# A four-layer adapter chain on eight cores: piece 5 of the gate and up weights exact, a reordered chain, and three subtractions on GpSimd

### Which function is being tuned?

```python
def layer0(x):                                   # 512 -> 1376 -> 512
    gate = x @ W_gate.T + 0.5 * (x @ A_gate.T) @ B_gate.T
    up   = x @ W_up.T   + 0.5 * (x @ A_up.T) @ B_up.T
    act  = silu(gate) * up
    return act @ W_down.T + 0.5 * (act @ A_down.T) @ B_down.T     # rank 16
def layer1(x): return (x @ B1.T) @ A1.T                           # rank 16
def layer2(x): return x @ W2.T + 0.5 * (x @ A2) @ B2.T            # rank 32
def layer3(x): return x @ W3.T + bias + (x @ A3.T) @ B3.T         # rank 16
x = x + layer0(x); x = x + layer1(x); x = x + layer2(x); x = x + layer3(x)
```

### Which lines change?

Piece 5 joins the exact ones, so it is not split any more, and the pieces of layers 2 and 3 reuse other places of the split tile. The low parts of the gate and up adapter rows (`gu_b_lo`) are made by GpSimd in place of VectorE, between its gathers, whose waits on pieces 6 and 10 go and one on piece 2 comes. The orders of ScalarE, VectorE and TensorE are changed: the splits of the l2 and l3 adapter columns move back, pieces 18 and 19 are split in halves, and VectorE's copy of x for layer 3 comes ahead of piece 19. TensorE starts with 12 warming products in place of 20 and has 10 more around layer 1. Two gathered tables have their rows padded (320 and 1408 columns). Left out of the diff are the declarations, the renamed semaphore counts and the host's padding.

```diff
--- before.py
+++ after.py
@@ -46,18 +46,18 @@
+EXACT = C0 + [5]
 OVER = {11: 2, 12: 3, 13: 4, 14: 5, 15: 6, 16: 7, 17: 8, 18: 9, 19: 10}
...
-SPLIT = C1 + C2 + DOWN + W2 + W3
+SPLIT = [n for n in C1 if n not in EXACT] + C2 + DOWN + W2 + W3
 SPLIT_AT = {n: sum(PIECE_COLS[m] for m in SPLIT[:i]) for i, n in enumerate(SPLIT) if n not in W2 + W3}
 SPLIT_COLS = SPLIT_AT[15] + 1024
-SPLIT_AT |= {n: SPLIT_AT[C1[i]] for i, n in enumerate(W2 + W3)}
-UNITS = [(n, None) for n in C1 + C2 + DOWN[:4]] + [(n, i) for n in (15, 16, 17) for i in range(2)] + \
-    [(n, None) for n in W3]
+SPLIT_AT |= {n: 1024 * i for i, n in enumerate(W2 + W3)}
+UNITS = [(n, None) for n in SPLIT[:-5]] + [(n, i) for n in SPLIT[-5:] for i in range(2)]
 UNIT_N = {u: i + 1 for i, u in enumerate(UNITS)}
...
@@ -287,6 +291,12 @@
+            def gu_b_lo(c):
+                pool.wait_ge(b_hi, B_N[f"gu{c}"])
+                nc.gpsimd.tensor_tensor(
+                    gu_b_chunk(gu_b_rows, slice(GU_B_ROWS, ROWS), c), gu_b_chunk(gu_b_raw, slice(0, BLOCK), c),
+                    gu_b_chunk(gu_b_rows, slice(0, BLOCK), c).bitcast(F32), ALU.subtract).then_inc(gu_b_ready, 1)
             nc.gpsimd.memset(identity[:, :], 0.0).then_inc(identity_zeroed, 1)
@@ -294,12 +304,14 @@
             gather("l0_a", l0_a_raw[:, :])
+            pool.wait_ge(w_landed[2], 16)
             gather("gu_b", gu_b_raw[:, :])
-            pool.wait_ge(w_landed[6], 16)
+            gu_b_lo(0)
+            gu_b_lo(1)
             gather("down_b", w_raw[TAIL:P, TAIL_AT:TAIL_AT + HID])
-            pool.wait_ge(w_landed[10], 16)
             gather("l1_a", l1_a_raw[:, :])
             gather("l1_b", l1_b_raw[:, :])
+            gu_b_lo(2)
             gather("l2_a", l2_a_raw[:, :])
...
@@ -322,6 +334,10 @@
                 copy(dst, src).then_inc(b_hi, 1)
+            def gu_b_hi(c):
+                both = slice(0, GU_B_ROWS)
+                b_hi_rows(gathered["gu_b"], gu_b_chunk(gu_b_rows, both, c), gu_b_chunk(gu_b_raw, both, c))
@@ -346,27 +362,23 @@
             copy(x_hl[:, 0, :], x_raw(0, KT)).then_inc(x_hi, 1)
-            unit_hi(5, None)
             act.wait_ge(low_done, LOW_N["gu"])
...
                                      scale=gu_scale[w]).then_inc(t_hi, 1)
-            b_hi_rows(gathered["gu_b"], gu_b_chunk(gu_b_rows, slice(0, GU_B_ROWS), 0),
-                      gu_b_chunk(gu_b_raw, slice(0, GU_B_ROWS), 0))
             unit_hi(6, None)
-            b_hi_rows(gathered["gu_b"], gu_b_chunk(gu_b_rows, slice(0, GU_B_ROWS), 1),
-                      gu_b_chunk(gu_b_raw, slice(0, GU_B_ROWS), 1))
+            gu_b_hi(0)
             unit_hi(7, None)
+            gu_b_hi(1)
+            unit_hi(8, None)
             silu(0)
-            b_hi_rows(gathered["gu_b"], gu_b_chunk(gu_b_rows, slice(0, GU_B_ROWS), 2),
-                      gu_b_chunk(gu_b_raw, slice(0, GU_B_ROWS), 2))
-            unit_hi(8, None)
+            gu_b_hi(2)
             a_hi("l0_a", down_a_cols, l0_a_raw[:, GU_A:GU_A + (FT - 1) * RANK], RANK)
+            unit_hi(9, None)
             act_hi_part(0, CHUNK_TILES[0])
-            unit_hi(9, None)
+            unit_hi(10, None)
             silu(1)
-            unit_hi(10, None)
             act_hi_part(1, CHUNK_TILES[1])
@@ -380,38 +392,39 @@
             b_hi_rows(gathered["l1_b"], l1_b_rows[:, :], l1_b_raw[:, :])
-            a_hi("l2_a", l2_a_cols, l2_a_raw[:, :], RANK2)
-            a_hi("l3_a", l3_a_cols, l3_a_raw[:, :], RANK)
             unit_hi(15, 0)
             unit_hi(15, 1)
+            a_hi("l2_a", l2_a_cols, l2_a_raw[:, :], RANK2)
             unit_hi(16, 0)
+            unit_hi(16, 1)
             x_copy("down", 0)
-            act.wait_ge(x0_transposed, 1)
-            copy(x0_raw[:, tile(0, 2)], banks[:, X1_T[0], 0:HALF]).then_inc(x0_ready, 1)
-            act.wait_ge(x0_transposed, 2)
-            copy(x0_raw[:, tile(2, 2)], banks[:, X1_T[1], 0:HALF]).then_inc(x0_ready, 1)
-            unit_hi(16, 1)
+            for h in range(2):
+                act.wait_ge(x0_transposed, h + 1)
+                copy(x0_raw[:, tile(2 * h, 2)], banks[:, X1_T[h], 0:HALF]).then_inc(x0_ready, 1)
+            unit_hi(17, 0)
             act.wait_ge(low_done, LOW_N["l1"])
             copy(t_l1[:, :], low("l1", slice(0, ROWS))).then_inc(t_hi, 1)
-            unit_hi(17, 0)
+            unit_hi(17, 1)
             for h in range(2):
...
                 x_hi_half(X1_T[h], 2 * h)
-            unit_hi(17, 1)
             b_hi_rows(l2_b_landed, l2_b_rows[0:ROWS, :], l2_b_raw[:, :])
...
             copy(t_l2[ROWS:P, :], t_l2[0:BLOCK, :]).then_inc(t_hi, 1)
-            unit_hi(18, None)
+            a_hi("l3_a", l3_a_cols, l3_a_raw[:, :], RANK)
+            unit_hi(18, 0)
+            unit_hi(18, 1)
             x_copy("l2", 0)
+            unit_hi(19, 0)
             act.wait_ge(x2_transposed, 1)
             x_hi_half(X3_T[0], 0)
-            b_hi_rows(gathered["l3_b"], l3_b_rows[:, :], l3_b_raw[:, :])
-            unit_hi(19, None)
+            unit_hi(19, 1)
             act.wait_ge(x2_transposed, 2)
             x_hi_half(X3_T[1], 2)
+            b_hi_rows(gathered["l3_b"], l3_b_rows[:, :], l3_b_raw[:, :])
             act.wait_ge(low_done, LOW_N["l3"])
...
@@ -476,63 +484,60 @@
             a_copies("l0_a", gu_a_cols, l0_a_raw[:, 0:GU_A])
-            unit_lo(5, None)
+            mid = slice(BLOCK, 2 * BLOCK)
             dve.wait_ge(t_hi, T_HI_N["up"])
             for w in range(2):
-                mid = slice(BLOCK, 2 * BLOCK)
                 nc.vector.scalar_tensor_tensor(
...
                     scalar=gu_scale[w][mid, :], op0=ALU.mult, op1=ALU.subtract).then_inc(t_ready, 1)
-            gu_b_lo(0)
             unit_lo(6, None)
-            gu_b_lo(1)
             unit_lo(7, None)
+            unit_lo(8, None)
             product(0)
-            gu_b_lo(2)
-            unit_lo(8, None)
             a_lo("down", down_a_cols, l0_a_raw[:, GU_A:GU_A + (FT - 1) * RANK], RANK)
+            unit_lo(9, None)
             act_lo_part(0, CHUNK_TILES[0])
-            unit_lo(9, None)
+            unit_lo(10, None)
             product(1)
-            unit_lo(10, None)
             act_lo_part(1, CHUNK_TILES[1])
...
             unit_lo(13, None)
+            a_copies("l1_a", l1_a_cols, l1_a_raw[:, :])
             unit_lo(14, None)
-            a_copies("l1_a", l1_a_cols, l1_a_raw[:, :])
             dve.wait_ge(b_hi, B_N["l1"])
             lo(l1_b_rows[2 * BLOCK:ROWS, :], l1_b_raw[0:BLOCK, :], l1_b_rows[0:BLOCK, :]).then_inc(b_ready, 1)
-            a_lo("l2", l2_a_cols, l2_a_raw[:, :], RANK2)
-            a_lo("l3", l3_a_cols, l3_a_raw[:, :], RANK)
             unit_lo(15, 0)
             unit_lo(15, 1)
+            a_lo("l2", l2_a_cols, l2_a_raw[:, :], RANK2)
             unit_lo(16, 0)
+            unit_lo(16, 1)
             x_copy("down")
-            unit_lo(16, 1)
-            mid = slice(BLOCK, 2 * BLOCK)
+            unit_lo(17, 0)
             dve.wait_ge(t_hi, T_HI_N["l1"])
             lo(t_l1[mid, :], low("l1", mid), t_l1[mid, :]).then_inc(t_ready, 1)
-            unit_lo(17, 0)
+            unit_lo(17, 1)
             for h in range(2):
                 x_lo_half(X_N["x1"][h], X1_T[h], 2 * h)
-            unit_lo(17, 1)
             dve.wait_ge(b_hi, B_N["l2"])
...
                 scalar=L2_SCALE, op0=ALU.mult, op1=ALU.subtract).then_inc(t_ready, 1)
-            unit_lo(18, None)
+            a_lo("l3", l3_a_cols, l3_a_raw[:, :], RANK)
+            unit_lo(18, 0)
+            unit_lo(18, 1)
             x_lo_half(X_N["x2"][0], X3_T[0], 0)
+            x_copy("l2")
+            unit_lo(19, 0)
+            x_lo_half(X_N["x2"][1], X3_T[1], 2)
+            unit_lo(19, 1)
             dve.wait_ge(b_hi, B_N["l3"])
...
                l3_b_rows[2 * BLOCK:ROWS + 1, :]).then_inc(b_ready, 1)
-            unit_lo(19, None)
-            x_copy("l2")
-            x_lo_half(X_N["x2"][1], X3_T[1], 2)
             dve.wait_ge(t_hi, T_HI_N["l3"] - 1)
@@ -562,9 +567,9 @@
                 else:
-                    k, w = n - 1, raw_piece(n)
-                    mm(gate_bank(0), x_raw(k), w[:, 0:HID])
-                    last = mm(up_bank(0), x_raw(k), w[:, HID:2 * HID])
+                    c, k, w = (0, n - 1, raw_piece(n)) if n in C0 else (1, n - C1[0], raw_piece(n))
+                    mm(gate_bank(c), x_raw(k), w[:, 0:HID], start=(k == 0))
+                    last = mm(up_bank(c), x_raw(k), w[:, HID:2 * HID], start=(k == 0))
                 last.then_inc(exact_used, 1)
...
@@ -613,13 +618,13 @@
             def pair(n, w_part, x, i=None, halves=BOTH):
-                u = (n, None) if (n, None) in UNIT_N else (n, i)
-                if w_part:
-                    pe.wait_ge(w_lo, UNIT_N[u])
-                else:
-                    pe.wait_ge(w_hi, UNIT_N[u])
                 source, first = (act_hl, DOWN[0]) if n in DOWN else (x_hl, W2[0] if n in W2 else W3[0])
                 for j in (range(2) if i is None else (i,)):
```

(58 more changed lines are left out.)

### Where does the old version spend its time?

The page is one execution under the profiler, slowest core; times in us unless marked ns, Lnnn a source line. Parts: engine busy times, 40 slices in busy tenths (PEclk is TensorE's granted clock), DMA queues, the critical chain, the costliest instruction groups (busy, mean ns, idle before and its releaser), DMA issues.

```text
span 65.2 us, 782 instructions; the slowest of 8 cores (62.9 to 65.2 us)
## 1 busy us (share of the span) xinstructions
PE 53.1 (81%) x289; PEld 41.2 (63%) x289; DVE 34.0 (52%) x53; ACT 30.4 (47%) x54; POOL 12.6 (19%) x14
## 2 busy tenths in 40 slices
PE   2999979907996999999899999896559999609940
PEld 2996343204654755899798798475259999409830
DVE  2020120010389999999847849782278733692120
ACT  2600300000599399785367591842649363902320
POOL 4018200000180003889884000000000000000000
PEclk9999999999999999999999999999965557999998
DMA  0995899999999999999999999500000000000003
GB/s 0 233 264 152 291 335 283 299 239 369 347 370 324 356 315 331 349 341 304 276 320 250 260 333 302 205 20 0 0 0 0 10 5 0 0 0 0 0 32 129
DMA packets 3939, 12.46 MB, mean 191 GB/s; under 512 B 664, under 2 KB 920, under 8 KB 3936
## 3 DMA queue, kind: packets, MB, share of 16 engines
q1 hardware_dynamic: 3392, 11.27, 55.0%
q0 software_dynamic: 400, 1.14, 6.8%
q10 hardware_dynamic: 144, 0.01, 0.2%
HBM read 12.16 MB, written 0.26 MB: 190 GB/s over the span
## 4 chain that ended last, share of the span: by engine, by line
DMA 35%; PE 22%; issue 13%; POOL 9%; ACT 6%; SPq 5%; DVE 4%; POOLq 2%
DMA w_raw<-gu 21%; PE banks L544 20%; DMA l_a_raw<-l_a,index 14%; SPq L266 5%; ACT w_hl L310 3%; POOL l_b_raw L285 3%; POOL l_a_raw L285 3%; DVE w_hl L425 3%; POOL w_raw L285 2%; POOLq L111 2%; PE banks L639 2%; ACT l_b_rows L310 1%; ACT x_raw L310 1%; ACT out_nat L310 1%; DVE x_nat L465 1%
## 5 line engine op out<-in xcount | busy, mean ns | idle before, releaser
L425 DVE TENSOR_TENSOR w_hl<-w_raw,w_hl 128x1024 fp32r<-128x1024 f32 (+2 forms) x18 | 19.5, 1091 | 10.4 <-ACT w_hl L310 9.9
L544 PE MATMUL banks<-w_hl,x_hl 128*128 128x256 f32 (+2 forms) x96 | 21.2, 359 | 0.9 <-ACT w_hl L310 0.8
L310 ACT ACTIVATE w_hl<-w_raw 128x1024 fp32r<-128x1024 f32 (+2 forms) x18 | 16.8, 942 | 8.5 <-DMA w_raw<-gu 8.4
L544 PEld LDWEIGHTS banks<-w_hl,x_hl 128*128 128x128 f32 x96 | 16.1, 217 | 3.2 <-DVE w_hl L425 1.3
L544 PE MATMUL banks<-w_raw 128*128 128x512 f32 x16 | 8.5, 659 | 2.6 <-DMA w_raw<-gu 2.6
L544 PE MATMUL banks<-w_hl,act_hl 128*128 128x256 f32 x60 | 9.2, 295 | 0.4 <-ACT w_hl L310 0.3
L544 PEld LDWEIGHTS banks<-w_hl,act_hl 128*128 128x128 f32 x60 | 7.7, 189 | 1.8 <-ACT w_hl L310 0.9
L285 POOL DMA_INDIRECT l_a_raw<-l_a,index x4 | 6.3, 1584 | 10.0 <-DMA w_raw<-gu 6.2
L544 PEld LDWEIGHTS banks<-w_raw 128*128 128x128 f32 x16 | 2.9, 206 | 7.0 <-DMA w_raw<-gu 4.4
L544 PE MATMUL banks<-warm 128*128 128x256 f32 x20 | 4.6, 423 | 1.2 <-DVE warm L467 1.2
L544 PEld LDWEIGHTS banks<-warm 128*128 128x128 f32 x20 | 4.3, 328 | 1.2 <-DVE warm L467 1.2
(11 more groups left out here) (65 smaller groups left out, 51.0 us busy)
## 6 DMA issues: line engine op xcount, KB each, us to landing
w_raw<-gu SPq DMA_DIRECT2D x7, 512.0 KB, 12.8
w_raw<-down_pairs SPq DMA_DIRECT2D x5, 512.0 KB, 16.1
w_raw<-l_w SPq DMA_DIRECT2D x4, 512.0 KB, 14.2
w_raw<-gu SPq DMA_DIRECT2D x2, 704.0 KB, 17.4
w_raw<-piece SPq DMA_DIRECT2D x1, 448.0 KB, 5.9
w_raw<-piece SPq DMA_DIRECT2D x1, 320.0 KB, 3.1
out<-out_nat SPq DMA_DIRECT2D x2, 128.0 KB, 1.7
w_raw<-down_tail SPq DMA_DIRECT2D x1, 192.0 KB
```

The lines of the kernel that those rows point to most:

```text
L310: return nc.scalar.activation(dst, src, ACT.Copy)
L425: return nc.vector.tensor_tensor(dst, src, hi.bitcast(F32), ALU.subtract)
L544: return nc.tensor.matmul(dst, stationary, moving, start=start, stop=True, skip_group_check=True)
```

### How fast was the old version?

| | before |
|---|---|
| median of 3 runs | 68.24 us (67.81 to 68.51) |
| profiled execution, time | 67.42 us |
| profiled execution, span of the slowest core (7) | 65.2 us |
| spans of the eight cores | 62.9 to 65.2 us |
| mean granted TensorE clock by core | 0.945 to 0.973 of full speed |
| busy: PE, DVE, ACT, POOL | 53.1, 34.0, 30.4, 12.6 us |
| HBM read | 12.16 MB |

### What was expected?

The prediction took the weight stream to bound the kernel until about 42 us, then a dependent chain of TensorE with ScalarE and VectorE copies. Sum: 68.24 - 0.8 - 2.0 + 0.3 - 1.4 = 64.3 us, range 62.3 to 66.9 us.

### Faster or slower?

The kernel now needs 8.3% less time.

The changed kernel takes 62.74 us (median of 4, 61.89 to 62.78) beside 68.38 us (67.81 to 68.83) of the kernel before: ratio 0.9175 with a 95% interval of 0.9021 to 0.933, written below as 0.9175 (0.9021 to 0.933). The profiled execution took 62.72 us; its slowest core, 5, has a span of 60.6 us.

The account below looks back on a forecast made before the run.

Parts of the forecast that it names:

- The end of layer 0: Layer 0's end: moving the l3 adapter copy after layer 2 and the l2 one behind piece 15 saves 0.8 us.
- The early part: Before layer 0's end: exact piece 5 and GpSimd's subtractions free engines, but pieces arrive at the stream's pace; counted zero.
- The strongest way to the other side: Layer 0: slow GpSimd subtractions delay the l2 gather and ScalarE, the clock falls anyway; 69.3 us, slower by over 1% at 0.07.
- The clock at layer 1: Around layer 1: ten warming matmuls hold TensorE's clock on most cores; 2.0 us gained, less 0.3 us for matmuls in the way.
- The 0.3 us for products that stand in the way: Around layer 1: the ten warming matmuls themselves delay TensorE's work, a loss of 0.3 us.
- The copy of x ahead of layer 3: Before layer 3: VectorE's copy of x's second half goes ahead of piece 19's low part, units halved; saves 1.4 us.

### Why the forecast came out: right in direction and range, wrong in most of its terms

The kernel was forecast at 64.3 us, within 62.3 to 66.9 us, and took 62.74 us, from 68.38 us; the gain was 5.6 us and not 4.0 us. The main cause is the chain of short steps from the last piece of the down projection (piece 15) on: with only that part changed the kernel took 63.01 us, ratio 0.9279 (0.9173 to 0.9386), beside 0.9175 (0.9021 to 0.933) for all of it. Behind layer 0 the changed kernel's cores are 4.5 us shorter in the mean, about 2.8 us by the new order and 1.7 us by the clock. What stands ahead, piece 5 exact and GpSimd's subtractions among it, shows no gain in any run. The forecast's terms missed to both sides, and 62.74 us lies only 0.4 us above the low end of the range.

- **The end of layer 0, forecast at 0.8 us: the new order gave 0.5 to 0.7 us there, but layer 0 ended no earlier, so this step failed.** The forecast took half of ScalarE's wait of 1.64 us for the l3 adapter gather on core 7. From the products on the activation's last rows to the first transposes core 7 took 3.48 us and the eight cores 3.12 us in the mean; with only the part from piece 15 on changed it was 2.59 us, with everything changed 2.45 us, on every core. Little of it is the wait that the forecast named: core 4, without it, and core 5, with 1.02 us of it, both took 2.92 us before, so it cost TensorE 0.56 us on core 7 and nothing on some cores. Layer 0 still ended at 43.79 us in the mean, after 43.86 us, since those products began later (next item). With the old early part it ended at 43.38 us, where single cores lie between 42.3 and 44.5 us. Nor is the weight stream the bound until 42 us, as the forecast began: in the changed kernel ScalarE's last wait for a piece ended at 19.41 us, and from there to 44.6 us the chain that ended last runs through splits, products and transposes. That the DMA engines are full to about 42 us says that there is data to carry, not that somebody waits for it.
- **The early part, forecast at zero: this failed too, it seems to cost about 0.5 us.** The four kernels with the old early part reach the products on the activation's last rows at 40.74 us in the mean of 32 cores, the four with the new one at 41.25 us. The cores scatter by 0.6 to 0.8 us (standard deviation); an estimate from this scatter puts the cost between 0.2 and 0.9 us. Some 0.26 us is GpSimd's work: with the three subtractions given back to VectorE, the way from ScalarE's split of piece 6 to the end of layer 0 took 24.85 us in place of 25.1 us on most cores. VectorE was spared 0.68, 0.68 and 0.52 us, 1.88 us in all. While GpSimd did them, at 2.0 us for each of the first two and 2.1 us for the third, VectorE's low parts of pieces 7 and 8 took 1.98 and 2.30 us in place of 1.23 us each, 1.82 us more. The Trainium skill, page "SBUF — State Buffer", section "Who interferes with whom", has it that a VectorE instruction with two SBUF inputs contends with a GpSimd instruction that reads SBUF; the traces agree, at 1.98 and 2.30 us for steps of 1.23 us. The strongest way to the other side, slow GpSimd work that holds the chain, was thus real but small. What makes the rest isn't known: piece 5 exact, the shorter start with 12 warming products and the gathers' new waits were not tried one by one.
- **The clock at layer 1, forecast at 2.0 us less 0.3 us: the mechanism was right, the size somewhat too large.** The ten warming products alone made the kernel before faster by a ratio of 0.9837 (0.9731 to 0.9943), 1.1 us where 1.7 us was counted, and 1.7 us is within the interval. In the profiles of the three kernels without them, 16 of 24 cores went through layer 2 with the granted clock at 0.50, the 1.2 GHz level, and in those of the five kernels with them none of 40 did. The two cores compared in the forecast differed by 2.4 us and not by 2.6 us, as core 4's first product stands at 46.90 us and not at 47.05 us; and core 7 was the worst: four other slowed cores took 5.4 to 5.5 us for what takes 4.4 us at full clock. The 0.3 us for products that stand in the way had no counterpart: the stretches that hold them kept their length.
- **The copy of x ahead of layer 3, forecast at 1.4 us: this term was too small.** With the copy alone moved ahead in the kernel before, the stretch between the two pairs of transposes for layer 3 fell from 3.92 to 1.65 us, though 0.6 us of it came back behind. With the whole old order of the tail put back into the changed kernel it took 65.16 us, 2.4 us more. That stretch went from 1.70 to 3.97 us, and what the forecast did not price followed it: behind the 2.16 us stall the clock fell on six of eight cores, and the last stretch took 5.13 us in place of 3.98 us. No core fell there in any kernel without that stall (0 of 40), and 15 of 24 did in those with it. So the order of the tail is worth 2.2 us on a core that keeps its clock (3.97 and 3.98 us against 1.70 and 4.08 us), and 3.3 us on one that falls.
- **Not in the forecast:** TensorE now does layer 1's two pairs of transposes one behind the other, the second 0.75 us after the first and no longer 1.49 us. With 0.05 us lost behind it, that is 0.7 us on every core.

The three sizes, 1.1, 2.4 and 0.7 us, make 4.2 of the 5.6 us. They come from different kernels and share the clock, and the rest isn't assigned. The profiled executions differ by less, 4.7 us (67.42 and 62.72 us), which fits the 4.5 us by stretches.

### What carries over to other kernels?

In a chain of short dependent steps, look first at the order in each helper engine's queue: a copy that TensorE waits for, behind steps that nobody needs yet, cost 2.2 us here, and more on the cores whose clock fell behind the stall. Count a TensorE stall with what follows it, the stretch at the lower clock, on all cores and not on the profiled one. Filler products in the gaps are worth trying alone: the ten added nothing to the stretches that they stand in. Before giving a helper's work to an idle engine, check that the two do not slow each other: here 1.88 us spared came back as 1.82 us. And where the landing of the weights varies by a microsecond from core to core, measure from a landmark in the trace: that way 0.26 us came out here that no median shows.

### What did the runs show of the hardware?

- Whether a gap drops the clock differs from core to core at the same work: without the ten products in the changed kernel, cores 1, 2, 3 and 5 fell, while 0, 4, 6 and 7 took 4.46 us at full clock. The Trainium skill, page "TensorE: Matmul & The Clock Gate", section "HAM oscillation — how this bites in real kernels", tells of waits for DMA that let the clock fall, so that the next block starts cold; the traces agree in kind, though TensorE waited here for VectorE: for 1.0 us at layer 1 (on its part of the adapter product's input, in the kernel before behind gaps of 0.56 and 0.47 us), and for 2.2 us ahead of layer 3 (on its copy of x).
- A subtraction of 32 x 512 floats took GpSimd 2.02 us (mean of two) and VectorE 0.68 us, a ratio of 3, with VectorE at work beside it. Not every pair slowed VectorE. The first subtraction had started before VectorE's step (21.07 and 21.97 us on core 5), which then took 1.98 us in place of 1.23 us; the third, of 32 x 352, started 0.3 us behind a step of VectorE, which kept its 1.62 us. That the order of the starts makes the difference was not tested. On core 5 of the changed kernel:

```profile
29.89 1.62 DVE L438 TENSOR_TENSOR w_hl<-w_raw,w_hl 128x1408 fp32r<-128x1408 f32 x1
30.19 2.12 POOL L296 TENSOR_TENSOR gu_b_rows<-gu_b_raw,gu_b_rows 32x352 fp32r<-32x352 f32 x1
```
